# Moving VectorE's side jobs inside and behind the loop of a fused attention and mixture-of-experts kernel on eight cores

## The chip, the cores and the metric

One Trainium2 chip; the program runs on all 8 of its cores, each with a share of the output and no exchange between cores during the run. The time is the device time of one execution in microseconds (us), that of the slowest core. TensorE does the matrix products, ScalarE the activation functions and many copies out of PSUM, VectorE elementwise work and sums, GpSimd small work on SBUF, SyncE issues the transfers. Each engine works through its own list of instructions in order and waits on semaphores that the others raise.

## The reference, cut to what matters

```python
# 1024 tokens of 128 features; 16 heads of 64; 8 experts with 512 hidden units, capacity 128 tokens each
shift = silu(cond) @ W_ada.T + b_ada
h = layernorm(x, ln1_g, ln1_b) + shift
q, k, v = split(h @ Wqkv.T)                     # per head; layernorm of every head of q and k
q, k = layernorm(q, qn_g, qn_b), layernorm(k, kn_g, kn_b)
attn = softmax(q @ k.T / 8)                     # within a sequence of 32 tokens
x = x + (attn @ v) @ Wout.T
gate = softmax(x @ Wgate.T)                     # 1024 x 8
vals, idx = top_k(gate.T, 128)                  # each expert takes its 128 best tokens
g = layernorm(x[idx], mlp_g, mlp_b)
y = gelu(g @ fc1[e].T + b1[e]) @ fc2[e].T + b2[e]
x[idx] += vals * y
# then four feed-forward stages, each: layernorm, modulation, matmul, gelu, matmul, gated residual
# then graph attention with adj (own 4 sequences, 20 neighbours, 11 labels):
cond_adj = adj.sum(-1); mask = cond_adj > 0; label_bias = adj @ w_bias + b_bias
```

## The kernel before, in words

The 1024 tokens are 8 groups of 128 (4 sequences of 32). Each core has a rotation of the groups in which its own group is number 0. It needs the gate of all 1024 tokens, because an expert's 128 best are chosen among all of them, but everything else for its own 128 alone. So the loop of 8 passes (i = 0 to 7) computes queries, keys and the attention weights of all groups, and folds values, output and gate weights into small products for the logits. The loop is a software pipeline: in pass i, `queries_keys` of group i, `heads_T` and `scores` of group i-1, softmax, `folded_values` and `weights_T` of group i-2 and `logits` of group i-3 run side by side.

The order in which each engine does this is written out by hand, in four blocks (vector, scalar, tensor, gpsimd) of the one program. What the change and the prediction touch:

- **VectorE**, per pass: `maximum` and `less_max` of group i-2 (L716, L723), `scale_heads` of group i-1, blocks 2 and 3 (L694), `modulate` (L668), `square_sum` 0 (L686), `denominator` and `reciprocal` (L727, L732), `affine_second` of group i-1 (L709), `square_sum` 1, then the side jobs of this pass, `copy_u4` (L700), `scale_heads` 0, `square_sum` 2, `scale_heads` 1, `square_sum` 3.
- **Side jobs for the own group** on VectorE: `own_blocks` (L803, passes 3 and 4), `gate_probs(0)` (five small instructions, L752 to L765, the own group's probabilities, pass 4), `own_tokens` (L808 to L812, pass 6), `compare(0)` (L774, pass 6) and the normalized own tokens `xnm` (L843, pass 7). Behind the loop: `compare(1)` to `compare(7)`, which find for each own token how many tokens of a group beat it, and the sums over the adjacency, `cond` (L883), `vb` (L893) and `amask` (L895).
- **TensorE** has a bank of PSUM per pass for the own group's work (`own_first`, `own_second`). `own_first(i)` comes after `folded_values`, and waits until ScalarE and VectorE have read the transposed keys out of the banks (`t_copied`, `k_copied`; the latter is raised by `affine_second`). In pass 4 it also waits for `prob_done` of `gate_probs(0)`, in pass 7 for `xnm_done`. `queries_keys(g, 3)`, `scores`, `weights_T`, `own_second` and `transpose_h` are queued behind it.
- **ScalarE**, end of a pass: `square` 3, `copy_aT` of group i-2 (L498, waits for `weights_T`), `head_log(g, 1)` (L465, waits for `square_sum` 3), the copies of `own_second`; then `head_power(g, 1)` (L471) at the start of the next pass. `heads_T(g, 0)` on TensorE waits for `copy_aT` of group g-2, since both use the same banks; `scale_heads(g, 2)` on VectorE waits for `head_power(g, 1)`.
- **Behind the loop**, TensorE mixes the rest of groups 5 to 7 with the experts: `expert_first(e)` (L1227, into the hidden units), `hidden(e)` on ScalarE (gelu, L509, behind a table load L597), `expert_second(e)` (L1240). `count(g)` (L1215) adds up the comparisons of group g and waits for `compare(g)`; `count(0)` to `count(4)` are in front of `expert_first(6)`, the others behind `expert_second(4)`. From the counts VectorE forms the weights `wgt` (L886), and adds the eight weighted outputs to x one after the other (L903), the bias product (L1328) among them (L900). Then the first feed-forward stage begins (L911).

## Time and profile before

| | |
|---|---|
| median of 3 runs | 161.71 us (161.03 to 162.03) |
| the profiled execution | 161.31 us |
| its span, slowest core (0) | 159.2 us, mean granted clock 0.954 |
| the spans of the other cores | 154.2 to 158.9 us, clock 0.946 to 0.989 |
| busy: TensorE, VectorE, ScalarE, GpSimd | 139.2 (87%), 115.6 (73%), 101.8 (64%), 36.2 us (23%) |
| chain that ended last | PE 57%, DVE 23%, issue 7%, ACT 6%, DMA 5% |

The span runs from the first to the last instruction of a core; around it lie another 2.1 us of the execution. In the rows PE is TensorE, PEld its weight loads, DVE VectorE, ACT ScalarE, POOL GpSimd; L12 is line 12 of the kernel. PEclk is the granted TensorE clock as a share of full speed: 1.00 is 2.4 GHz, 0.50 is 1.2 GHz, and a number between them is the mean over a stretch that had both.

### The profile page before, as it was taken

What the parts mean: (1) busy time and instruction counts of PE and PEld (TensorE: products, weight loads), DVE (VectorE), ACT (ScalarE), POOL (GpSimd) and SP (SyncE); (2) the same over time, 40 slices, a digit from 0 to 9 for tenths busy, and PEclk for the clock granted to TensorE, in tenths of its full rate; (3) what the DMA queues carried; (4) which work ended last, traced back from release to release, by engine and by line L of the source; (5) the groups of instructions that cost most, each with busy time, mean ns of one, the idle gap of its engine ahead of it and who ended that gap; (6) DMA issues with size and microseconds to landing.
All of it is one profiled execution on the core that took longest, in us unless ns stands there. A gap on an engine that the chain in (4) does not pass through costs nothing.

```text
span 159.2 us, 4833 instructions; the slowest of 8 cores (154.2 to 159.2 us)
## 1 busy us (share of the span) xinstructions
PE 139.2 (87%) x1947; PEld 98.1 (62%) x1947; DVE 115.6 (73%) x258; ACT 101.8 (64%) x212; POOL 36.2 (23%) x58
## 2 busy tenths in 40 slices
PE   7679899998999829999998878975999988999982
PEld 5554677763656415666675347854999645568652
DVE  0577736968999997888869996889963734555494
ACT  3104538579796952896972976649966285767370
POOL 1529000899251070066023010200000200000000
PEclk9999975999999996999999999998799999999998
DMA  5999987000432600713400000000000000000000
GB/s 111 194 376 296 332 299 288 37 2 6 143 125 39 229 0 4 231 37 76 196 4 0 6 0 4 0 4 0 4 4 0 2 0 4 0 0 0 0 4 21
DMA packets 3934, 12.24 MB, mean 77 GB/s; under 512 B 700, under 2 KB 1224, under 8 KB 3784
## 3 DMA queue, kind: packets, MB, share of 16 engines
q1 hardware_dynamic: 3912, 11.93, 23.9%
q8 instruction: 16, 0.26, 0.8%
q14 instruction: 6, 0.05, 0.1%
HBM read 11.86 MB, written 0.07 MB: 75 GB/s over the span
## 4 chain that ended last, share of the span: by engine, by line
PE 57%; DVE 23%; issue 7%; ACT 6%; DMA 5%; POOL 1%; SPq 1%; DVEq 0%; ACTq 0%
PE PS_ALL L1013 12%; PE PS_ALL L1027 7%; PE PS_ALL L1240 6%; PE PS_ALL L1227 5%; DMA wqk<-in_wqk 5%; DVE ss L686 4%; DVE qkn L694 4%; PE PS_ALL L1039 4%; PE PS_ALL L1062 2%; DVE attnT_own L803 2%; PE PS_ALL L1099 2%; PE PS_ALL L1360 2%; PE PS_ALL L1369 1%; PE PS_ALL L1006 1%; PE PS_ALL L1205 1%
## 5 line engine op out<-in xcount | busy, mean ns | idle before, releaser
L1013 PE MATMUL PS_ALL<-wqk,hT 128*128 128x512 f32 x64 | 35.4, 645 | 1.1 <-DVE qkn L694 0.8
L694 DVE TENSOR_TENSOR qkn<-PS_ALL,rstd 128x512 f32<-128x512 f32 x32 | 21.2, 684 | 4.3 <-ACT rstd L471 4.3
L686 DVE TENSOR_REDUCE ss<-sq 128x8 f32<-128x512 f32 x32 | 21.8, 680 | 1.8 <-ACT sq L459 1.5
L459 ACT ACTIVATE sq<-PS_ALL 128x512 f32<-128x512 f32 x32 | 19.0, 597 | 5.5 <-PE PS_ALL L1013 5.2
L1027 PEld LDWEIGHTS PS_ALL<-early,qkn 128*128 128x128 f32 x128 | 15.3, 148 | 10.4 <-DVE qkn L694 5.5
L1027 PE MATMUL PS_ALL<-early,qkn 128*128 128x128 f32 x128 | 18.8, 286 | 2.1 <-DVE qkn L694 1.4
L487 ACT ACTIVATE kT<-PS_ALL,early 64x512 f32<-64x512 f32 x24 | 17.8, 773 | 0.2
L361 POOL TENSOR_TENSOR smx<-smx,rden 128x512 f32<-128x512 f32 x6 | 6.3, 1048 | 43.3 <-DVE rden L732 43.3
L1013 PEld LDWEIGHTS PS_ALL<-wqk,hT 128*128 128x128 f32 x64 | 10.9, 205 | 5.0 <-issue 3.9
L479 ACT ACTIVATE qT<-PS_ALL,early 128x512 f32<-128x512 f32 x16 | 11.7, 776 | 1.4 <-PE PS_ALL L1027 1.4
L1039 PEld LDWEIGHTS PS_ALL<-kT,qT 128*32 128x32 f32 x512 | 7.7, 112 | 6.5 <-issue 6.3
L509 ACT ACTIVATE hid<-PS_ALL,early 128x128 f32<-128x128 f32 x32 | 8.7, 369 | 2.7 <-PE PS_ALL L1227 2.7
L1006 PE MATMUL PS_ALL<-fc,early 128*128 128x512 f32 (+1 forms) x24 | 10.1, 508 | 0.0
L1240 PE MATMUL PS_ALL<-fc,hid 128*128 128x128 f32 x64 | 9.7, 300 | 0.3 <-ACT hid L509 0.3
L498 ACT COPY aT<-PS_ALL 128x512 f32<-128x512 f32 x8 | 4.7, 592 | 7.7 <-PE PS_ALL L1062 7.7
L709 DVE TENSOR_SCALAR kT<-PS_ALL,early 64x512 f32<-64x512 f32 x8 | 6.6, 820 | 4.2 <-PE PS_ALL L1027 3.9
L465 ACT ACTIVATE vpe<-ss,eps 128x16 f32<-128x16 f32 x16 | 4.9, 308 | 6.6 <-DVE ss L686 6.4
L1240 PEld LDWEIGHTS PS_ALL<-fc,hid 128*128 128x128 f32 x64 | 8.6, 209 | 0.7 <-issue 0.5
L1039 PE MATMUL PS_ALL<-kT,qT 128*32 128x64 f32 x512 | 9.0, 223 | 0.0
L1227 PE MATMUL PS_ALL<-gT,fc 128*128 128x128 f32 x64 | 8.8, 284 | 0.0
L774 DVE TENSOR_TENSOR cmp<-wout_nat,padj 128x1024 bf16<-128x1024 f32 x7 | 8.4, 1222 | 0.3
L1227 PEld LDWEIGHTS PS_ALL<-gT,fc 128*128 128x128 f32 x64 | 7.9, 197 | 0.1
(213 smaller groups left out, 258.0 us busy)
## 6 DMA issues: line engine op xcount, KB each, us to landing
fc<-in_fc SPq DMA_DIRECT2D x8, 512.0 KB, 4.8
mid_sb<-in_mid SPq DMA_DIRECT2D x1, 1666.0 KB, 17.8
wqk<-in_wqk SPq DMA_DIRECT2D x4, 256.0 KB, 7.8
rows_sb<-in_rows SPq DMA_DIRECT2D x1, 774.0 KB, 20.0
mid_sb<-in_mid SPq DMA_DIRECT2D x1, 512.0 KB, 9.0
wout_nat<-in_wout_nat SPq DMA_DIRECT2D x1, 512.0 KB, 9.8
wv_nat<-in_wv_nat SPq DMA_DIRECT2D x1, 512.0 KB, 12.2
wv<-in_wv SPq DMA_DIRECT2D x1, 512.0 KB, 13.0
```

The lines of the kernel that those rows point to most:

```text
L459: AC(sq[:, c % 2, :], qk_bank(c), ACT.Square).then_inc(sq_done, 1)
L479: AC(qT[:, rs, :], heads_bank(g, r).rearrange("p (r t) -> p r t", r=4), ACT.Identity, scale=col("qn_g"), bias=col("qn_b")).then_inc(t_copi ...
L487: last = AC(kT[hs, rs, :, par, :], heads_bank(g, r)[hs, :].rearrange("p (r b t) -> p r b t", r=4, t=N), ACT.Identity, scale=col("kn_g")[hs ...
L509: AC(hid[:, e % NHID, c, :], hid_bank(e)[:, P * c:P * (c + 1)], ACT.Gelu_apprx_tanh, bias=col(f"b1_{e}_{c}")).then_inc(hid_done, 1)
L686: V.tensor_reduce(ss[:, 8 * c:8 * (c + 1)], sq[:, c % 2, :].rearrange("p (h d) -> p h d", d=HD), AX.X, ALU.add).then_inc(ss_done, 1)
L694: V.tensor_tensor(heads(qkn[:, cs]), heads(qk_bank(c)), over(rstd[:, 8 * c:8 * (c + 1)], 8, HD), ALU.mult).then_inc(qkn_done, 1)
L1006: M(out[:, 0:width], ident, fc1[:, 0, 0:width], start=True, stop=True, skip_group_check=True)
L1013: M(qk_bank(c), hT[:, P * g:P * (g + 1)], wqk[:, CH * c:CH * (c + 1)], start=True, stop=True).then_inc(qk_mm, 1)
L1027: last = TR(heads_bank(g, r)[:, P * j:P * (j + 1)], qkn[:, CH * r + P * j:CH * r + P * (j + 1)], ident)
L1039: last = M(S0[bs, :].rearrange("p (u r m) -> p u r m", u=2, m=N)[:, :, r, :], qT[:, r, bs], kT[:, r, b, :, :], start=True, stop=True)
L1227: last = M(hid_bank(e)[:, P * c:P * (c + 1)], fc1[:, e, P * c:P * (c + 1)], gT[:, :], start=True, stop=True)
L1240: last = M(out_of(e), hid[:, e % NHID, c, :], fc2[:, e, c, :], start=(c == 0), stop=(c == DC - 1))
```

## The change

It changes only orders; no operation is added, removed or altered in size.

- VectorE in the loop: `gate_probs(0)` of pass 4 goes from behind `own_blocks` to right behind `square_sum` 0. The sums `cond` and `vb` and the mask `amask` come from behind the loop to the same place of pass 5. `own_tokens` of pass 6 goes from in front of the gate's maximum and `copy_u4` to behind `square_sum` 2. `xnm` of pass 7 goes to right in front of `square_sum` 0. `compare(0)` leaves the loop.
- VectorE behind the loop: `compare(0)` and `compare(1)` come after `copy_u4(7)`, which itself goes behind the last softmax; `compare(1)` was in front of `maximum(7)`. `gate_probs(2)`, `gate_logits(3)` and `gate_probs(3)` stand one comparison later or so. The bias product is added behind expert 5 instead of expert 6.
- ScalarE: `head_log(g, 1)` goes in front of `copy_aT`; in pass 1, `head_power(0, 1)` goes behind `square` 0 and `copy_modulation`.
- TensorE: in pass 1, `heads_T(0, 1)` goes in front of the first half of `fold_gate`, and `own_second(1)` in front of `scores(0)`. Behind the loop, `expert_first(0)` goes in front of `heads_T(7, 0)`, `logits(6)` in front of `expert_first(3)`, and the transpose of the weights and the bias product each one expert sooner.

```diff
@@ scalar
             for i in range(G):
                 g, g1, g2 = i, i - 1, i - 2
-                if g1 >= 0:
+                if g1 > 0:
                     head_power(g1, 1)
...
                 if i == 1:
                     copy_modulation()
+                    head_power(g1, 1)
...
                 square(g, 3)
+                head_log(g, 1)
                 if g2 >= 0:
                     copy_aT(g2)
-                head_log(g, 1)
@@ vector, loop
+                if i == 7:
+                    dve.wait_ge(rstd2_done, 1)
+                    V.tensor_scalar(xnm[:, :], x[:, 0, :], mv2[:, 0:1], rstd2[:, 0:1], ALU.subtract, ALU.mult).then_inc(xnm_done, 1)
                 square_sum(g, 0)
+                if i == 4:
+                    gate_probs(0)
+                if i == 5:
+                    dve.wait_ge(adj_done, 2)
+                    V.tensor_reduce(cond[:, :], adjf[:, :].rearrange("p (k l) -> p k l", l=L), AX.X, ALU.add).then_inc(cond_done, 1)
+                    V.tensor_reduce(vb[:, :], adjw[:, :].rearrange("p (k l) -> p k l", l=L), AX.X, ALU.add).then_inc(vb_done, 1)
+                    dve.wait_ge(cond_done, 1)
+                    V.tensor_scalar(amask[:, :], cond[:, :], 0.0, None, ALU.is_gt).then_inc(amask_done, 1)
...
                 if i in (3, 4):
                     own_blocks((2 * i - 6, 2 * i - 5))
-                if i == 4:
-                    gate_probs(0)
-                if i == 6:
-                    own_tokens()
-                    compare(0)
-                if i == 7:
-                    dve.wait_ge(rstd2_done, 1)
-                    V.tensor_scalar(xnm[:, :], x[:, 0, :], mv2[:, 0:1], rstd2[:, 0:1], ALU.subtract, ALU.mult).then_inc(xnm_done, 1)
...
                 scale_heads(g, 0)
                 square_sum(g, 2)
+                if i == 6:
+                    own_tokens()
                 scale_heads(g, 1)
                 square_sum(g, 3)
@@ vector, behind the loop
             gate_probs(1)
-            compare(1)
             maximum(G - 1)
             less_max(G - 1)
             dve.wait_ge(u4_mm, G)
             gate_logits(2)
-            copy_u4(G - 1)
             denominator(G - 1)
             reciprocal(G - 1)
             dve.wait_ge(rden_done, G)
             V.tensor_tensor(by_head(smx[:, :]), by_head(smx[:, :]), over(rden[:, :], H, N), ALU.mult).then_inc(attn_done, 1)
+            copy_u4(G - 1)
+            compare(0)
+            compare(1)
+            gate_probs(2)
             compare(2)
             compare(3)
-            gate_probs(2)
+            gate_logits(3)
             compare(4)
-            gate_logits(3)
             compare(5)
+            gate_probs(3)
             compare(6)
-            gate_probs(3)
             compare(7)
-            dve.wait_ge(adj_done, 2)
-            V.tensor_reduce(cond[:, :], adjf[:, :].rearrange("p (k l) -> p k l", l=L), AX.X, ALU.add).then_inc(cond_done, 1)
...
+            weigh(0, 0)
+            weigh(1, 1)
+            dve.wait_ge(wgtT_mm, 1)
+            V.tensor_copy(wgtT[:, :], WGT_T).then_inc(wgtT_done, 1)
+            for e in range(2, 6):
+                weigh(e, e)
+            dve.wait_ge(b2_mm, 1)
+            dve.wait_ge(comb_done, 6)
+            V.tensor_tensor(x[:, 0, :], x[:, 0, :], BIAS, ALU.add).then_inc(comb_done, 1)
+            weigh(7, 6)
+            weigh(8, 7)
@@ tensor, loop
                 if g1 >= 0:
                     heads_T(g1, 0)
+                    heads_T(g1, 1)
                 if i == 1:
                     fold_gate(range(4))
-                if g1 >= 0:
-                    heads_T(g1, 1)
...
+                if i == 1:
+                    own_second(i)
                 if g1 >= 0:
                     scores(g1)
                 if g2 >= 0:
                     weights_T(g2)
-                own_second(i)
+                if i > 1:
+                    own_second(i)
@@ tensor, behind the loop
+            expert_first(0)
             heads_T(G - 1, 0)
             heads_T(G - 1, 1)
-            expert_first(0)
...
             folded_values(G - 1)
+            logits(G - 2)
             expert_first(3)
-            logits(G - 2)
...
             expert_first(7)
-            expert_second(5)
             pe.wait_ge(wgt_done, 1)
             TR(WGT_T, wgt[:, :], ident).then_inc(wgtT_mm, 1)
-            expert_second(6)
+            expert_second(5)
             pe.wait_ge(wgtT_done, 1)
             M(BIAS, wgtT[:, :], b2[:, :], start=True, stop=True).then_inc(b2_mm, 1)
+            expert_second(6)
             expert_second(7)
```

`weigh(n, e)` waits for expert e's product (`fc2_mm`) and for n earlier additions, then adds that output, weighted, to x.

## Rows read from the trace of the kernel before

**Rows 1.** Windows of core 0: stretch, length, busy time per engine, PEclk, DMA share, GB/s
```profile
50.00:64.40 14.40, 10.65 (x175) 6.61 (x174) 12.88 (x27) 8.70 (x18) 2.80 (x7) 0.88 0.25 75
...
109.50:125.30 15.80, 15.49 (x203) 14.74 (x204) 11.26 (x30) 12.08 (x34) 0.65 (x2) 0.89 0.01 2
```

**Rows 2.** Timeline of VectorE, pass 3: start, length, engine, line, operation
```profile
41.11 0.68 DVE L716 TENSOR_REDUCE mx<-PS_ALL 128x16 f32<-128x512 f32 x1
...
46.98 1.42 DVE L803 STREAM_TRANSPOSE attnT_own<-attn_own 32x512 f32<-32x512 f32 x2
48.43 0.17 DVE L741 TENSOR_REDUCE gmax<-PS_ALL 128x1 f32<-128x8 f32 x1
...
51.30 0.68 DVE L716 TENSOR_REDUCE mx<-PS_ALL 128x16 f32<-128x512 f32 x1
```

**Rows 3.** Timeline of VectorE, passes 4 and 5; in brackets idle time before, and releaser
```profile
58.71 0.16 DVE L752 TENSOR_REDUCE gden<-gsub 128x1 f32<-128x8 f32 x1
...
59.71 0.29 DVE L700 COPY u<-PS_ALL 128x128 f32<-128x128 f32 x1
...
63.51 0.69 DVE L716 TENSOR_REDUCE mx<-PS_ALL 128x16 f32<-128x512 f32 x1
...
65.47 1.29 DVE L694 TENSOR_TENSOR qkn<-PS_ALL,rstd 128x512 f32<-128x512 f32 x2 [0.54 <-ACT rstd L471]
...
67.95 0.69 DVE L727 TENSOR_REDUCE den<-smx 128x16 f32<-128x512 f32 x1 [0.34 <-ACT smx L493]
...
68.95 0.82 DVE L709 TENSOR_SCALAR kT<-PS_ALL,early 64x512 f32<-64x512 f32 x1
```

**Rows 4.** Timeline of VectorE, pass 6
```profile
82.30 0.29 DVE L808 TENSOR_TENSOR x<-x,PS_ALL 128x128 f32<-128x128 f32 x1 [1.44 <-PE PS_ALL L1130]
...
83.05 1.21 DVE L774 TENSOR_TENSOR cmp<-wout_nat,wv 128x1024 bf16<-128x1024 f32 x1
84.18 0.18 DVE L741 TENSOR_REDUCE gmax<-PS_ALL 128x3 f32<-128x24 f32 x1
```

**Rows 5.** Timeline of TensorE, from pass 1 to the last expert
```profile
19.92 1.03 PE L1099 MATMUL PS_ALL<-early,wout_nat 128*128 128x8 f32 x8 [0.55 <-ACT ada_raw L538]
...
59.42 1.09 PE L1197 MATMUL PS_ALL<-early,prob 128*128 128x128 f32 x4 [3.16 <-DVE prob L758]
60.30 1.91 PE L1013 MATMUL PS_ALL<-wqk,hT 128*128 128x512 f32 x2
...
85.51 1.10 PE L1013 MATMUL PS_ALL<-wqk,hT 128*128 128x512 f32 x2 [0.77 <-DVE qkn L694]
...
93.12 0.30 PE L1134 MATMUL PS_ALL<-early,xnm 128*128 128x128 f32 x1 [1.10 <-DVE xnm L843]
...
108.52 0.66 PE L1062 MATMUL PS_ALL<-early,smx 128*128 128x128 f32 x4 [1.93 <-DVE smx L872]
...
124.06 1.16 PE L1240 MATMUL PS_ALL<-fc,hid 128*128 128x128 f32 x8
```

**Rows 6.** Timeline of ScalarE, end of pass 7
```profile
95.99 0.58 ACT L498 COPY aT<-PS_ALL 128x512 f32<-128x512 f32 x1 [1.02 <-PE PS_ALL L1062]
```

**Rows 7.** Timeline of VectorE behind the loop, to the last comparison and the counts
```profile
104.44 0.68 DVE L716 TENSOR_REDUCE mx<-PS_ALL 128x16 f32<-128x512 f32 x1
...
116.54 1.23 DVE L774 TENSOR_TENSOR cmp<-wout_nat,padj 128x1024 bf16<-128x1024 f32 x1
...
120.86 0.17 DVE L886 SCALAR_TENSOR_TENSOR wgt<-PS_ALL,prob 128x8 f32<-128x8 f32 x1 [2.58 <-PE PS_ALL L1215]
```

**Rows 8.** Timeline of VectorE, the weighted sum and the start of the next stage
```profile
123.77 0.60 DVE L893 TENSOR_REDUCE vb<-adjw 128x40 f32<-128x440 f32 x1
124.29 0.18 DVE L895 TENSOR_SCALAR amask<-cond 128x40 f32<-128x40 f32 x1
...
125.73 0.29 DVE L900 TENSOR_TENSOR x<-x,PS_ALL 128x128 f32<-128x128 f32 x1
...
126.86 0.30 DVE L911 BATCH_NORM_STATS2 fst<-x 128x6 f32<-128x128 f32 x1
```

More of the change, by code:

```diff
@@ L883, in _, with weigh @@
-            V.tensor_reduce(cond[:, :], adjf[:, :].rearrange("p (k l) -> p k l", l=L), AX.X, ALU.add).then_inc(cond_done, 1)
             dve.wait_ge(count_mm, 1)
             V.scalar_tensor_tensor(wgt[:, :], COUNT, float(CAP), prob[:, 0, :], ALU.is_lt, ALU.mult).then_inc(wgt_done, 1)
+            def weigh(n, e):
+                dve.wait_ge(fc2_mm, max(e + 1, 4))
+                need(dve, comb_done, n)
+                V.scalar_tensor_tensor(x[:, 0, :], out_of(e), wgt[:, e:e + 1], x[:, 0, :], ALU.mult, ALU.add).then_inc(comb_done, 1)
@@ L887, in _ @@
             dve.wait_ge(wgt_done, 1)
-            for e in range(E):
-                if e == 2:
-                    dve.wait_ge(wgtT_mm, 1)
-                    V.tensor_copy(wgtT[:, :], WGT_T).then_inc(wgtT_done, 1)
-                if e == 4:
-                    V.tensor_reduce(vb[:, :], adjw[:, :].rearrange("p (k l) -> p k l", l=L), AX.X, ALU.add).then_inc(vb_done, 1)
-                    dve.wait_ge(cond_done, 1)
-                    V.tensor_scalar(amask[:, :], cond[:, :], 0.0, None, ALU.is_gt).then_inc(amask_done, 1)
-                if e == E - 1:
-                    dve.wait_ge(b2_mm, 1)
-                    dve.wait_ge(comb_done, E - 1)
-                    V.tensor_tensor(x[:, 0, :], x[:, 0, :], BIAS, ALU.add).then_inc(comb_done, 1)
-                dve.wait_ge(fc2_mm, max(e + 1, 4))
-                need(dve, comb_done, e if e < E - 1 else E)
-                V.scalar_tensor_tensor(x[:, 0, :], out_of(e), wgt[:, e:e + 1], x[:, 0, :], ALU.mult, ALU.add).then_inc(comb_done, 1)
+            weigh(0, 0)
```

## The prediction

> **What bounds the kernel now.** I read the spans of the cores first, then the busy shares, the chain that ended last, and the timelines of TensorE and VectorE side by side, pass by pass. All cores show the same pattern, so core 0, the slowest, is followed. TensorE is busy 87% of the span and no transfer ends a wait behind the first 12 us, so the question is which TensorE waits remain and what VectorE's order has to do with them. They are few and large [rows 5]: 3.16 us before the own probabilities (pass 4), 0.77 at the start of pass 7, 1.10 before the own normalized tokens (pass 7), 1.93 before the last softmax weights, 0.55 in pass 1; two more in pass 7 and behind the loop, of 0.79 and 0.77, have no row in the list. All but that of pass 1 and the last are ended by VectorE, which is late because its side jobs stand ahead of what TensorE needs. The clock adds to it: 0.88 in the stretch of pass 4 and 0.89 in the experts' [rows 1]. A full-speed share of 0.88 over 14.4 us means 3.4 us at 1.2 GHz instead of 2.4 GHz, so 1.7 us lost; the other stretch comes to 1.7 us too.
>
> **A pass of VectorE** is the ruler. Pass 3 took 10.19 us from one maximum to the next, without a wait; in it the block transposes took 1.45 and the gate's maximum with its subtraction 0.29 [rows 2], so a pass without side jobs is 8.45. One of TensorE needs 9.0 to 10, by its timeline. Wherever VectorE's side jobs exceed about 1 us, VectorE sets the pace.
>
> **The change part by part.** The times are those of the profiled execution; each step gives how much earlier something happens.
>
> *Pass 1, TensorE.* The second head transpose fills most of the 0.55 us wait [rows 5] for the copy of the modulation: 0.45 earlier. The price, `scale_heads(0, 2)` 0.5 us later, falls into an idle stretch of VectorE of 3.9 us, and the folded values ahead of `scores(0)` delay the first maximum by 0.7, given back because the copy of the folded values no longer holds up ScalarE. Bounds: nothing, or 0.55.
>
> *Pass 4.* The five probability instructions take 1.00 us [rows 3], wherever they stand. Moved forward, `prob_done` comes at 55, and `own_first(4)` now waits for `affine_second` (`k_copied`), which is pushed back by the same 1.00 us to an end at 57.1, instead of 59.4 [rows 5]: 2.3 sooner. The pass on VectorE becomes 8.45 + 1.45 + 1.00 = 10.90, because its last `square_sum` no longer waits for products behind the probabilities; it was 63.51 − 51.30 = 12.21 [rows 2, 3]. That is 1.31; with the first step, pass 5 starts 1.76 earlier on VectorE, at 61.75.
>
> *Pass 5.* The adjacency sums now cost something. By start to start the two sums take 0.52 each (123.77 to 124.29) and the mask 0.18 at most [rows 8]: 1.22. They stand in front of `affine_second`, whose end releases TensorE. It started 68.95 − 63.51 = 5.44 after the start of the pass [rows 3]. Of that, 0.54 and 0.34 were waits for ScalarE; they mostly go, since the sums cover the exponentials, and some 0.25 is left for `head_power`, which now has the copy of aT and an own copy in front of it. New: 5.44 − 0.88 + 0.25 + 1.22 = 6.03, so 67.8 instead of 68.95: 1.15 of the 1.76 us survives. If the waits stay, only 0.3 does. TensorE then idles some 1.2 us here, where it did not before.
>
> The Trainium skill bears on this price (VectorE: DVE Perf Modes, "The DRAIN you can't avoid"): an operation does not start before the pipeline of the one before it has emptied, though a later section exempts instructions that nothing holds. If it held here, the sums would cost their full lengths, 0.60 + 0.60 + 0.18 = 1.38, and the result would be 0.16 us later. The trace disagrees: starts are 0.52 apart where the record is 0.60 long [rows 8], so the spacing is used.
>
> *Pass 6.* VectorE stood 1.44 us before the own tokens, then ran `compare(0)`, 1.13 by start to start [rows 4]; the maximum, `copy_u4`, both scalings and TensorE's next pass were queued behind. Behind `square_sum` 2, VectorE reaches the own tokens at about 81.4, and the product (ready at 82.3 − 1.15 = 81.1) is there. Both go: 1.15 + 1.44 + 1.13 = 3.7 earlier for VectorE at pass 7. The own tokens' 0.75 us (82.30 to 83.05) stay. TensorE loses its 0.77 wait [rows 5]: 1.9 earlier. The own layernorm on GpSimd has 4 us until `xnm` and is hidden.
>
> *Pass 7.* TensorE's 0.79 and 1.10 waits go too, as `xnm` is ready long before: 1.9 + 0.8 + 1.1 = 3.8 earlier at `own_first(7)`. VectorE's wait for the first rstd, so far covered by `xnm`, costs it 0.3, so 3.4.
>
> *Behind the loop.* `head_log` ahead of `copy_aT` saves VectorE 0.2 to 0.3 at `scale_heads(7, 2)`: 3.6 earlier. The 0.77 wait of TensorE is filled by `expert_first(0)`, but `scores(7)` waits for the key copies that follow from VectorE, so 3.6 counts there. The maximum of group 7 stood behind `compare(1)` until 104.44 [rows 7], though the scores were there at 103.6: another 0.8. So 4.4 earlier at the last softmax, at the gelu table load behind the gate's exponential, and at the first `expert_second`. `logits(6)` ahead of `expert_first(3)` is what lets the gate's exponential be in time.
>
> *Counts.* Now 8 comparisons instead of 6 stand between the last softmax and `count(7)`. The last ended at 117.68 [rows 7]; it ends at 117.7 − 4.4 + 2 × 1.14 = 115.6. TensorE wants it at 120.25 − 4.4 = 115.85. The old slack of 2.4 us becomes 0.3, just enough. 4.4 stays, and more isn't to be had: if the clock doesn't fall this time (a wait of about 1.3 in two pieces replaces 1.93), TensorE's 1.7 us are taken back by VectorE.
>
> *Weighted sum.* VectorE was behind: the last product was there at 124.06 + 1.16 = 125.22 [rows 5], the next stage began at 126.86 [rows 8]. Freed of the sums and mask and with the bias added before expert 6, only one addition of 0.36 us is left after that product: 125.22 + 0.06 + 0.38 = 125.66, so 1.2 earlier.
>
> **Sum.** 4.4 + 1.2 = 5.6 us. 161.31 − 5.6 = 155.7 for the profiled execution, whose time lies 0.4 below the median: 156.1 forecast for the median. The stages behind 126.86 are untouched.
>
> **The rivals.**
> *B, the clock or a copy takes part back.* TensorE now has waits of about 1 us in passes 4 and 5 each (for `copy_aT` too, now behind `head_log` and so behind `square_sum` 3: 0.31 for the logarithm and 0.58 for the copy [rows 6]). After 3.16 and 1.93 us of waiting the clock was down, after 1.10 not [rows 1, 5]. A fall in pass 5 or 6 costs what it cost in pass 4: 1.91 instead of 1.02 for two products of 512 columns [rows 5], 1.7 us in all; one to two: 157.8 to 159.5. The Trainium skill (TensorE: Matmul & The Clock Gate, Part 1) has the clock as two levels, with the lower one the default that activity releases. By that rule a stream with more small gaps is the more exposed one, which is this rival.
> *C, the comparisons become the bound.* If something in the 11 us behind the last softmax is 1 us slower than I have it (the third exponential waits for `logits(7)`), count 7 waits for VectorE; at most the two moved comparisons, 2.3, are lost: 157.1 to 158.4.
> *D, slower than before.* One chain: `square_sum` 3 → `head_log` → `copy_aT` (0.95) → two head transposes, products, third transposes (2.2) → `affine_second`. VectorE itself needs 4.4 to get there, so there is 1.2 us of room. It decides if TensorE's clock stays at 1.2 GHz: the 2.2 become 4.4, the own copy adds 0.5, the chain is 5.9, and each of five passes takes 1.5 longer: 156.1 + 7.5 = 163.6. Against it: the clock was at 1.00 in pass 7 in spite of waits of 0.77 to 1.10.
> *E, the clock recovers.* The lost 1.7 us of pass 4 lie under VectorE's pace, but the early stage, which differs by 3 us between cores, may gain from the filled wait: 154.
> *F, the wait only changes its name.* `k_copied` replaces `prob_done` in pass 4, the sums eat the rest in pass 5, and little is gained but the last step: 160.3.
>
> **Chances.** Forecast 0.52 (its own range 155 to 157); B 0.20; C 0.09; D 0.04; E 0.08; F 0.07. The range for 8 times in 10 leaves out most of D, F and the ends of B and E: 154.3 to 159.4. A measurement of this kernel tells about 1% from no change, 160.1 to 163.3: faster 0.88, same 0.08, slower 0.04.
>
> **What would show it.** On VectorE: passes of about 10.9, 10.1 and 9.9 us for 4 to 6; no wait at the own tokens; the last comparison ends about 2 us earlier, not 4. On TensorE: pass 4's wait before the own probabilities about 1 us and now ended by the keys' affine; a new one in pass 5; those of pass 7 gone. The wait of `wgt` for the counts falls from 2.58 [rows 7] to under 0.5. The next stage starts under 0.5 us after the last expert's product. It would be wrong if TensorE's clock falls in passes 5 to 7, or if the waits for `copy_aT` exceed 1.5 us.

## The result, and the profile after

| | before | changed |
|---|---|---|
| median of 4 runs each | 161.41 us (161.03 to 162.03) | 153.83 us (153.42 to 154.14) |
| the profiled execution | 161.31 us | 153.67 us |
| its span, slowest core | 159.2 us (core 0), clock 0.954 | 151.6 us (core 4), clock 0.996 |
| spans of all cores | 154.2 to 159.2 us | 149.5 to 151.6 us |

The ratio is 0.953, 95% interval 0.9479 to 0.9581. The direction was forecast, the size was not: 7.6 us in place of 5.6, and 0.5 us below the lower end of the range. The clock says most about it. In the profiled execution before, 0.011 to 0.054 of full speed was missing in the mean of a core; in that of the changed kernel it is 0.005 at most, in its other executions 0.014. (In some executions, that profiled before the change among them, one die is slower than the other at a lower clock; the counts of cores below leave these out, and where a median without them differs by more than 0.3 us from that of all, it stands behind it, called undisturbed.)

Windows of core 4 of the changed kernel, the slowest now (stretch, length, busy time per engine, PEclk, DMA share, GB/s): the first two lie in the early stage, the third answers to pass 4 and the last to the experts of [rows 1].
```profile
10.00:20.00 10.00, 8.06 (x38) 5.09 (x38) 7.79 (x15) 3.94 (x13) 4.02 (x3) 1.00 1.04 344
20.00:30.00 10.00, 9.44 (x117) 7.26 (x116) 8.27 (x22) 6.77 (x16) 3.48 (x5) 1.00 0.72 252
50.00:60.00 10.00, 8.64 (x172) 5.49 (x169) 9.64 (x21) 7.14 (x15) 2.81 (x7) 1.00 0.29 98
100.00:115.00 15.00, 13.52 (x203) 12.16 (x194) 13.77 (x29) 12.89 (x36) 0.00 (x0) 1.00 0.01 2
```
The same early stretch on core 0 of the kernel before, which the prediction had not looked at:
```profile
17.00:22.00 5.00, 4.45 (x28) 3.47 (x29) 3.76 (x7) 2.38 (x7) 0.00 (x0) 0.96 0.98 329
22.00:28.00 6.00, 6.00 (x20) 4.41 (x20) 2.66 (x11) 3.72 (x8) 0.00 (x0) 0.50 0.76 276
```
The wait of 0.55 us that stands first in [rows 5] ended at 19.92. From 22 to 28 the granted clock was 0.50, which is 1.2 GHz, for 6 us with TensorE busy throughout: 3 us of full-speed work lost, in a stretch where TensorE sets the pace. (The fall begins at 21.6.)

VectorE of the changed kernel, core 4, from pass 4 to the next stage (start, length, line, operation, idle time before it and releaser):
```profile
48.56 0.68 DVE L717 TENSOR_REDUCE mx<-PS_ALL 128x16 f32<-128x512 f32 x1
...
51.94 0.15 DVE L753 TENSOR_REDUCE gden<-gsub 128x1 f32<-128x8 f32 x1
...
59.56 0.68 DVE L717 TENSOR_REDUCE mx<-PS_ALL 128x16 f32<-128x512 f32 x1
...
63.14 0.60 DVE L833 TENSOR_REDUCE cond<-adjf 128x40 f32<-128x440 f32 x1
...
64.27 0.68 DVE L728 TENSOR_REDUCE den<-smx 128x16 f32<-128x512 f32 x1
...
65.26 0.82 DVE L710 TENSOR_SCALAR kT<-PS_ALL,early 64x512 f32<-64x512 f32 x1
...
79.23 0.29 DVE L809 TENSOR_TENSOR x<-x,PS_ALL 128x128 f32<-128x128 f32 x1
...
91.73 1.29 DVE L695 TENSOR_TENSOR qkn<-PS_ALL,rstd 128x512 f32<-128x512 f32 x2 [0.96 <-ACT rstd L471]
92.94 0.68 DVE L717 TENSOR_REDUCE mx<-PS_ALL 128x16 f32<-128x512 f32 x1
...
98.35 0.69 DVE L717 TENSOR_REDUCE mx<-PS_ALL 128x16 f32<-128x512 f32 x1 [0.55 <-PE PS_ALL L1046]
...
111.26 2.36 DVE L775 TENSOR_TENSOR cmp<-wout_nat,padj 128x1024 bf16<-128x1024 f32 x2
114.06 0.17 DVE L891 SCALAR_TENSOR_TENSOR wgt<-PS_ALL,prob 128x8 f32<-128x8 f32 x1 [0.45 <-PE PS_ALL L1222]
...
118.46 0.35 DVE L897 SCALAR_TENSOR_TENSOR x<-PS_ALL,wgt,x 128x128 f32<-128x128 f32 x1 [0.54 <-PE PS_ALL L1247]
118.85 0.29 DVE L918 BATCH_NORM_STATS2 fst<-x 128x6 f32<-128x128 f32 x1
```
The sums, the own tokens (without their 1.44 us) and the counts (0.45 in place of 2.58) stand where the prediction put them. So do the own probabilities, which are done 3.9 us after the start of pass 4.

TensorE of the same core, from pass 1 to the first feed-forward stage:
```profile
19.13 1.07 PE L1034 MATMUL PS_ALL<-early,qkn 128*128 128x128 f32 x8
20.07 1.03 PE L1106 MATMUL PS_ALL<-early,wout_nat 128*128 128x8 f32 x8
...
49.60 1.07 PE L1034 MATMUL PS_ALL<-early,qkn 128*128 128x128 f32 x8 [1.31 <-ACT aT L498]
...
54.72 0.62 PE L1204 MATMUL PS_ALL<-early,prob 128*128 128x128 f32 x4 [0.59 <-issue]
...
60.60 1.12 PE L1034 MATMUL PS_ALL<-early,qkn 128*128 128x128 f32 x8 [1.37 <-ACT aT L498]
...
66.18 1.09 PE L1212 MATMUL PS_ALL<-attnT_own,v_own 128*64 128x128 f32 x16 [0.89 <-ACT kT L487]
...
87.03 0.30 PE L1141 MATMUL PS_ALL<-early,xnm 128*128 128x128 f32 x1
...
102.29 0.66 PE L1069 MATMUL PS_ALL<-early,smx 128*128 128x128 f32 x4 [0.28 <-DVE smx L876]
...
118.99 1.99 PE L1013 MATMUL PS_ALL<-fc,early 128*128 128x512 f32 x4
120.81 0.27 PE L1365 MATMUL PS_ALL<-early,fxn 128*128 128x128 f32 x1
```
Pass 1 has no wait any more. Of the waits of 3.16, 0.77, 1.10 and 1.93 us [rows 5] a pause of 0.59, which no engine ends, and a wait of 0.28 are left. New are the two that the copy of aT ends (1.31 and 1.37), and one of 0.89 in pass 5 for the keys. A third wait for the copy of aT, in the head transposes behind the loop, is 0.97 and was 0.77.

The sum by VectorE's milestones, earlier by how much: once for the slowest cores (0 before, 4 now), once for two cores whose clock was 1.00 up to 50 us (4 before, 0 now). Core 4 before has one fall all the same, in pass 4.

| from → to | slowest cores | earlier by | other pair | earlier by | forecast |
|---|---|---|---|---|---|
| start → maximum of pass 3 | 41.11, 38.08 | 3.03 | 37.09, 36.51 | 0.58 | 0.45 |
| pass 3 → `wgt` | 79.75, 75.98 | 3.77 | 78.85, 75.53 | 3.32 | 3.95 |
| `wgt` → next stage | 6.00, 4.79 | 1.21 | 6.00, 4.79 | 1.21 | 1.2 |
| next stage → end of VectorE | 30.37, 30.75 | −0.38 | 30.35, 30.75 | −0.40 | 0 |
| all | 157.23, 149.60 | 7.63 | 152.29, 147.58 | 4.71 | 5.6 |

The two columns differ by 2.9 us, 2.45 of it in the first row, but the second is not free of the clock. Pass 4 took 12.21 us on core 0 of the kernel before and 12.26 on core 4, both with a fall in it. On core 1 of the same execution, with the same wait of 3.16 us but a clock of 1.00, it took 10.99:
```profile
49.00 0.68 DVE L716 TENSOR_REDUCE mx<-PS_ALL 128x16 f32<-128x512 f32 x1
...
59.99 0.69 DVE L716 TENSOR_REDUCE mx<-PS_ALL 128x16 f32<-128x512 f32 x1
```
```profile
50.00:60.00 10.00, 6.24 (x158) 3.91 (x157) 9.64 (x22) 6.89 (x13) 2.80 (x7) 1.00 0.17 67
```
Core 5 shows the same (11.00). Passes 4 and 5 together, to the maximum at 69.73 on core 1, took 20.7 us on cores 1 and 5, 22.2 to 22.3 on cores 0 and 4, and take 21.3 in the changed kernel: without a fall, its order makes them half a microsecond longer.

The early stage can be measured apart from its start, from the six products of 512 columns at 12 to 13 us to the maximum of pass 3. With the old orders it took 25.4 us on the cores whose clock stayed up (2, 4 and 7), 28.06 on core 0, where it fell at 21.6; in the changed kernel it takes 24.6 on every core. The orders are worth 0.8 there, the fall 2.6.

An estimate from these stretches and the last one (from the maximum of group 7 to `wgt`, 15.4 us on cores 4 and 7 before, 16.4 on core 0 with a fall in it): of the 7.6 us on the slowest cores some 5.1 are clock (2.6 early, 1.5 in passes 4 and 5, 1.0 behind the loop). The same sum over stretches without a fall gives 3.4 for the orders alone. What exceeds 7.6 in this sum went to a later start of core 4 (0.4) and a pause in its pass 6 (0.4). The 4.7 of the second column is the same 3.4 and 1.5 of clock, less 0.2 of start.

### The profile page after: what moved, and what is told of

The parts are those of the page before. It is cut to its first block, busy times and chain, and to the rows that moved or that the text cites. A ratio compares the mean times of both kernels' runs of the same rounds, so it can differ in the third digit from the quotient of the medians.

```text
span 151.6 us, 4833 instructions; the slowest of 8 cores (149.5 to 151.6 us)
## 1 busy us (share of the span) xinstructions
PE 134.3 (89%) x1947; PEld 95.0 (63%) x1947; DVE 115.6 (76%) x258; ACT 100.8 (67%) x212; POOL 35.4 (23%) x58
## 4 chain that ended last, share of the span: by engine, by line
PE 38%; DVE 26%; issue 11%; ACT 9%; POOL 8%; DMA 5%; SPq 1%; DVEq 0%; ACTq 0%
PE PS_ALL L1020 8%; DMA wqk<-in_wqk 5%; DVE cmp L775 4%; DVE ss L687 4%; PE PS_ALL L1034 4%; DVE qkn L695 3%; ACT kT L487 3%; PE PS_ALL L1013 3%; POOL x L365 3%; PE PS_ALL L1046 2%; PE PS_ALL L1247 2%; DVE attnT_own L804 2%; PE PS_ALL L1369 2%; PE PS_ALL L1069 2%; PE PS_ALL L1137 2%
## 5 line engine op out<-in xcount | busy, mean ns | idle before, releaser
L1020 PE MATMUL PS_ALL<-wqk,hT 128*128 128x512 f32 x64 | 32.7, 601 | 0.4 <-POOL wqk L374 0.2
L1034 PEld LDWEIGHTS PS_ALL<-early,qkn 128*128 128x128 f32 x128 | 14.3, 142 | 12.4 <-issue 8.7
L1034 PE MATMUL PS_ALL<-early,qkn 128*128 128x128 f32 x128 | 17.8, 276 | 3.8 <-ACT aT L498 3.6
L1020 PEld LDWEIGHTS PS_ALL<-wqk,hT 128*128 128x128 f32 x64 | 10.1, 191 | 3.5 <-issue 2.3
L1247 PE MATMUL PS_ALL<-fc,hid 128*128 128x128 f32 x64 | 8.6, 279 | 0.5 <-ACT hid L509 0.5
L1247 PEld LDWEIGHTS PS_ALL<-fc,hid 128*128 128x128 f32 x64 | 7.7, 192 | 0.9 <-issue 0.8
L728 DVE TENSOR_REDUCE den<-smx 128x16 f32<-128x512 f32 x8 | 5.5, 682 | 1.3 <-ACT smx L493 1.3
```

Source lines behind the costliest of these rows:

```text
L1020: M(qk_bank(c), hT[:, P * g:P * (g + 1)], wqk[:, CH * c:CH * (c + 1)], start=True, stop=True).then_inc(qk_mm, 1)
L1034: last = TR(heads_bank(g, r)[:, P * j:P * (j + 1)], qkn[:, CH * r + P * j:CH * r + P * (j + 1)], ident)
L1247: last = M(out_of(e), hid[:, e % NHID, c, :], fc2[:, e, c, :], start=(c == 0), stop=(c == DC - 1))
```

## The experiments

"Lost to the clock" below is (1 − mean granted clock) × span of a core: the full-speed work that it did not do, some of it hidden under VectorE. It is counted over all executions and cores of a kernel. The kernel before lost 7.9 us on the slowest core in the mean, and 3 us or more on 136 of 184 cores; the changed kernel 1.2 to 1.3 us, and 3 us or more on 0 of 56. Medians set side by side without a word are of the same chip.

That count says how much a core lost, not where. The profiled executions show the place, and all 16 of them together give the plainest result. The wait of 0.55 us in pass 1 stands open in four kernels (the one before, VectorE's order alone, the changed kernel with the old pass 1, and with the old half of it that has the wait). On 9 of their 32 cores the granted clock falls to 0.50 between 0.6 and 1.8 us behind it. In the other twelve, which have the wait filled or gone, no core of 96 falls there. A second kind of early fall, beginning between 27.5 and 31 us, stands in both: on 7 of the 32 cores and 8 of the 96. No experiment took away what that one follows.

**The pass-1 orders alone, in the kernel before.**
```diff
-                if g1 >= 0:
+                if g1 > 0:
                     head_power(g1, 1)
...
                     heads_T(g1, 0)
+                    heads_T(g1, 1)
                 if i == 1:
                     fold_gate(range(4))
...
+                if i == 1:
+                    own_second(i)
                 if g1 >= 0:
                     scores(g1)
```


> The kernel before with only the edits of pass 1 (TensorE's second head transpose ahead of the first half of the folded gate, folded values ahead of the scores, ScalarE's power behind the copy of the modulation). Theory 1, the wait of 0.55 us in pass 1 of the kernel before is what the fall of TensorE's clock at 20 to 30 us follows: the granted clock from 20 to 30 us is 1.00 on all cores (it was 0.66 to 0.95 on five of them) and the slowest core gains 2.3 to 3.0 us: 158.4 to 159.1. Theory 2, the step is worth only its own 0.45 us as I forecast, and the clock was a chance of that execution: 161.0, low stretches as before.


160.16 us against 162.25 (undisturbed 161.56); ratio 0.9878 (0.9836 to 0.9921), a gain of 1.3 to 2.7 us. That is more than 0.45, and less than theory 1 had, since the late stretches keep their falls. Core 2:
```profile
50.00:60.00 10.00, 6.84 (x155) 4.41 (x154) 8.46 (x19) 5.04 (x10) 2.80 (x7) 0.83 0.01 4
100.00:110.00 10.00, 7.47 (x145) 6.08 (x145) 8.72 (x20) 7.73 (x23) 0.00 (x0) 0.84 0.01 2
```
From 20 to 30 us the clock was below 1.00 on 1 of 8 cores, in the kernel before on 5. That one fall begins at 28.8, so none is left right behind the place of the wait, where the kernel before has 3 (cores 0, 3 and 5).

**Two unused transposes in that wait, in the kernel before.**
```diff
                 if i == 1:
+                    for _ in range(2):
+                        M(tb(0)[:, 0:P], ident, ident, start=True, stop=True, skip_group_check=True)
                     fold_gate(range(4))
```


> The kernel before with two matrix products of 128 columns, whose result nobody reads, put into TensorE's wait of 0.55 us in pass 1; no order is changed. Theory 1 (the clock falls behind this wait): clock 1.00 from 20 to 30 us on all cores, and nearly all of the gain of the pass 1 edits less their own 0.45 us: 159 to 159.5. Theory 2 (the order itself, or the folded values ahead of the scores, brought the early gain): low stretches stay, 161.4 within 0.5.


160.82 against 162.25 (undisturbed 160.43 against 161.56); 0.9965 (0.9901 to 1.0028). Falls from 20 to 30 on 2 of 8 cores instead of 5, both beginning at 28 us or later, but no certain gain, and neither theory's range was met: passes 4 and 5 and the experts lose as before, and set the slowest core. The time decides nothing.

**The changed kernel with the old pass 1** (the first diff undone).


> The changed kernel with pass 1 in the old order. Theory 1: the low clock of 20 to 30 us comes back on some cores, the spread of the cores' spans widens from 2 to 4 or 5 us, and the time is 156 to 156.8, where my forecast had it. Theory 2: 154.3.


157.57, where the changed kernel has 153.97: 3.6 us, 0.8 more than theory 1 had at most. 9 of 24 cores lose 3 us or more, the slowest 5.3; the three cores at a clock of 1.000 have spans of 150.5 to 152.2 us, against 149.5 to 151.6 in the changed kernel. Core 4, in the early stage:
```profile
18.92 1.03 PE L1105 MATMUL PS_ALL<-early,wout_nat 128*128 128x8 f32 x8 [0.55 <-ACT ada_raw L538]
19.80 0.70 PE L1033 MATMUL PS_ALL<-early,qkn 128*128 128x128 f32 x4
20.30 1.92 PE L1019 MATMUL PS_ALL<-wqk,hT 128*128 128x512 f32 x2
```
```profile
20.00:30.00 10.00, 10.00 (x99) 7.08 (x97) 5.48 (x17) 5.61 (x11) 2.16 (x3) 0.66 0.85 282
```
The products that begin 1.38 us behind the wait, two of 512 columns, take 1.92 us; core 0, with the same wait at the same time, took 1.02 and kept 1.00. The same code falls on some cores and not on others; the time of the chip is the slowest of the eight.

**VectorE's order alone, in the kernel before** (the two VectorE parts of the change).


> The kernel before with VectorE's whole new order and nothing else. By my terms it brings all but the early 0.45, the 0.2 of the logarithm, the filled wait in front of the last head transposes and a part of the last 1.2 us (the bias product is still behind expert 6 on TensorE): 4 us, 157.4. If theory 1 holds for pass 1, the low clock at 20 to 30 us stays and the time is 157 to 158. A rival: the new order of ScalarE and TensorE behind the loop matters little, and what is missing to the changed kernel (153.8) is only the early 2.5 to 3 us: 156.5.


158.99 against 162.25 (undisturbed 161.56); 0.9805 (0.9734 to 0.9876), above the expected range. From 50 to 70 us the clock is 1.00 on all eight cores, which only 2 of 8 had before. (In all profiled kernels with the wait of 3.16 us, 14 of 24 cores fall between 54 and 60 us; of the thirteen with VectorE's new order, no core of 104.) But from 100 to 110 it is low on 5. Core 1:
```profile
50.00:60.00 10.00, 7.84 (x167) 5.20 (x167) 9.64 (x21) 7.17 (x15) 2.80 (x7) 1.00 0.30 90
...
100.00:110.00 10.00, 7.92 (x77) 7.18 (x77) 9.75 (x19) 9.69 (x26) 0.00 (x0) 0.66 0.01 2
```
```profile
101.85 0.83 PE L1068 MATMUL PS_ALL<-early,smx 128*128 128x128 f32 x4 [1.72 <-DVE smx L875]
103.04 2.04 PE L1246 MATMUL PS_ALL<-fc,hid 128*128 128x128 f32 x8 [0.36 <-ACT hid L509]
```
Behind 1.72 us of waiting an expert takes 2.04 us instead of 1.13. TensorE's part of the change brings this wait down to 0.28: it is 0.28 too where ScalarE's logarithm is put back, below.

**The changed kernel once more.**


> The changed kernel once more, on the chip of its variants: 153.8 within 0.8; time lost to the low clock (one minus the granted clock, times the span) of the slowest core 1 to 2 us, where the kernel before loses 7 to 8.


153.97 (ratio 0.9473, 0.9396 to 0.955), 0 of 24 cores at 3 us.

**The logarithm behind the copy of aT again**, in the changed kernel.
```diff
                 square(g, 3)
-                head_log(g, 1)
                 if g2 >= 0:
                     copy_aT(g2)
+                head_log(g, 1)
```


> The changed kernel with ScalarE's logarithm again behind the copy of aT. TensorE's waits for that copy in passes 3, 4 and behind the loop (1.31, 1.37 and 0.97 us) go. My reading, VectorE sets the pace there: no gain from it, and the scaling behind the loop 0.2 later, so within 0.3 of the changed kernel. Rival: those waits cost something, since the pass 3 of the changed kernel is 0.3 longer than before: 0.3 to 0.8 faster.


152.89 against 153.97; ratio 0.9445 (0.9367 to 0.9522). Undoing this part gains 1 us by the medians, above both expectations; the intervals of the two ratios overlap, since one of its four executions took 154.52 with a core that lost 3.4 us to the clock. The traces are closer: from the maximum of pass 3 to `wgt` the cores without a pause take 74.8 us instead of 75.5, so 0.8 us. ScalarE at the end of pass 4, core 0, changed kernel first, then this one:
```profile
58.11 0.31 ACT L465 ACTIVATE vpe<-ss,eps 128x16 f32<-128x16 f32 x1 [2.15 <-DVE ss L687]
58.32 0.57 ACT L498 COPY aT<-PS_ALL 128x512 f32<-128x512 f32 x1
```
```profile
57.32 0.59 ACT L498 COPY aT<-PS_ALL 128x512 f32<-128x512 f32 x1 [0.33 <-PE PS_ALL L1069]
...
59.14 0.31 ACT L465 ACTIVATE vpe<-ss,eps 128x16 f32<-128x16 f32 x1 [1.23 <-DVE ss L687]
```
In the changed kernel the finished aT lies behind a logarithm that waits 2.15 us for VectorE. With the copy first it runs in the gap, and TensorE's wait in pass 5 is 0.94 instead of 1.37, and for another copy of ScalarE's. Even VectorE's wait for the last rstd, which the order was to shorten, is smaller with it undone: 0.62 us instead of 0.96, again on core 0 of each.

**One filler product instead of two ahead of the first feed-forward stage** (`stay_busy(bank(2), 1)`), in the changed kernel.


> The changed kernel with one instead of two of the dummy products that keep TensorE busy ahead of the first feed-forward stage. They run 1.99 us from 118.99 and hold the transpose of the normalized tokens back until 120.81, though the tokens are there at 120.3; before they were late enough to hide. The stage's first transpose comes 0.4 us sooner: 0.4 us faster. Rival: the gap lets the clock fall in the first stage, 1 us slower.


153.86 against 153.97, not to be told apart by the medians, where 0.4 was expected. The trace shows the part: next stage → end 30.37 us, as before the change, instead of 30.75, since the transpose again waits for its input:
```profile
118.39 1.12 PE L1013 MATMUL PS_ALL<-fc,early 128*128 128x512 f32 x2
119.75 0.33 PE L1365 MATMUL PS_ALL<-early,fxn 128*128 128x128 f32 x1 [0.24 <-DVE fxn L922]
```

**Pass 6 and 7 of VectorE as before** (own tokens, then `compare(0)`, ahead of the gate's maximum; `xnm` behind `square_sum` 1), in the changed kernel.


> The changed kernel with the own tokens, compare(0) and the normalized own tokens at their old places of VectorE's order; everything else as changed. My terms: pass 6 of VectorE 2.6 us longer (its wait of 1.44 for the own product and the comparison of 1.13), TensorE waits again in pass 7, and one comparison of 1.14 less behind the loop, where the comparisons are the bound: about 1.5 slower, 155.3. Rival: TensorE's waits bring a low clock back, 2.5 to 3.5 slower, 156.5 to 157.


156.45 against 153.97: 2.5 us, which is the rival's price and not the 1.5 of the terms. Pass 6 on VectorE takes 13.6 us again. The waits return, and with them, on 2 of 8 cores, a clock of 0.83 from 80 to 90. From the maximum of pass 3 to `wgt` those two take 78.7 us, the six others 77.5 to 77.6, the changed kernel 75.5: 2.0 us without a fall, 3.1 with one. Core 4:
```profile
81.31 1.10 PE L1020 MATMUL PS_ALL<-wqk,hT 128*128 128x512 f32 x2 [0.77 <-DVE qkn L695]
83.91 1.74 PE L1034 MATMUL PS_ALL<-early,qkn 128*128 128x128 f32 x8 [1.50 <-ACT aT L498]
```

**The two halves of pass 1.** Only `heads_T(0, 1)` and `head_power` as before, which brings back the wait:


> The changed kernel, of pass 1 only the two head transposes and ScalarE's power in the old order (the folded values stay ahead of the scores): the wait of 0.55 us for the copy of the modulation is back. If this wait is what the low clock from 20 to 30 us follows, that stretch is below 1.00 on two to five cores and the time is 156.5 to 157.6, as with all of pass 1 undone (157.6). If the other half, the scores' wait, is: 154.0 to 154.5 with a clock of 1.00.


Only `own_second(1)` behind `scores(0)` again:


> The changed kernel, of pass 1 only the scores ahead of the folded values again: TensorE waits 0.6 us for the copy of the keys in front of the scores. If only the earlier wait matters: 153.9 to 154.3, clock 1.00. If this one does: the clock falls from 25 to 35 us on several cores, 156 or more.


156.5 and 154.08. The half with the wait is worth 2.4 us. The other one is worth nothing that the median shows (153.97 for the changed kernel, on another chip); in the early stage of the traces it is 0.15 us of the 0.8, the half with the wait 0.65 without a fall. 10 of 32 cores lose 3 us or more with the first, 0 of 32 with the second. The second has a new wait of 0.61 us at 24.67, ahead of `scores(0)`, and the clock stays up behind it. (All of pass 1 undone cost 3.6, more than its halves together: its slowest cores lost 5.1 to 5.6 us to the clock, those of the half with the wait 3.4 to 3.7.)

**The old pass 1 with the two unused transposes in its wait**, in the changed kernel.


> The changed kernel with all of pass 1 in the old order (157.6 without more) and two unread products of 128 columns in TensorE's wait of 0.55 us. If the idle time itself is what the clock answers to, fewer cores have the low stretch and the time is 155 to 156; the slowest core loses 2 to 3 us to the clock instead of 5.3. If it is something else about the order, 157.6 stays.


The clock did what the theory says: 1 of 32 cores loses 3 us or more. The time hardly did: 156.51 (undisturbed 156.03), above the 155 to 156 that was expected. 0.75 us went behind the loop. TensorE and VectorE of core 0:
```profile
99.58 0.23 PE L1087 MATMUL PS_ALL<-u,aT 128*32 128x8 f32 x3 [0.55 <-issue]
```
```profile
99.92 0.18 DVE L741 TENSOR_REDUCE gmax<-PS_ALL 128x3 f32<-128x24 f32 x1 [1.20 <-PE PS_ALL L1087]
```
TensorE pauses 0.55 us inside the logits, with no releaser; in the changed kernel this wait of VectorE is 0.47. The two added products had moved the pause, it seemed. Two more runs asked for that.

**The same filler with the length of TensorE's list kept**: two of the seven products that only keep TensorE busy ahead of the loop are taken out.
```diff
-            for _ in range(7):
+            for _ in range(5):
                 M(S1[:, 0:2 * P].rearrange("p (r t) -> p r t", t=P), ident, ...)
```


> The changed kernel with the old order of pass 1 and two unused transposes in its wait, as before; in front of the loop two of the seven products that only keep TensorE busy are taken out, so that TensorE's list has the same length as without the two. T1 (the wait of 0.55 us brings the clock falls of 20 to 30 us, and the 0.75 us that the run with the filler lost behind the loop came from a pause of TensorE's own that the two added products moved from the fourth expert into the logits): the clock stays at 1.00 in 20 to 30 us on all but at most one or two of the cores, the pause without a releaser stands in the fourth expert's first product again and no longer in the logits, VectorE waits 0.5 us for the logits instead of 1.20, and the median is 154.4 to 155.6 us, 1 to 2 above the changed kernel. T2 (the filler costs those 0.75 us in another way, or the falls come with the old order, whatever stands in the wait): 156.3 us or more.


154.69 (ratio 0.9564, 0.9529 to 0.9598). Core 0:
```profile
17.63 0.61 PE L1271 MATMUL PS_ALL<-early 128*128 128x128 f32 x4
18.35 1.03 PE L1105 MATMUL PS_ALL<-early,wout_nat 128*128 128x8 f32 x8
...
99.00 1.05 PE L1233 MATMUL PS_ALL<-gT,fc 128*128 128x128 f32 x7 [0.23 <-issue]
```
```profile
98.58 0.18 DVE L741 TENSOR_REDUCE gmax<-PS_ALL 128x3 f32<-128x24 f32 x1 [0.46 <-PE PS_ALL L1087]
```
The first row has the two added products; those behind them, which waited 0.55 us before, start without a wait. The pause is back in the expert's products, the logits come in 0.46. The old pass 1 with its wait filled stands within 1 us of the changed kernel, and with the wait open it stood at 157.57; both of these are of another chip. 1 of 48 cores loses 3 us or more.

**The changed kernel with nine such products instead of seven.**


> The changed kernel with nine instead of seven products that only keep TensorE busy in front of the loop: the list of TensorE is longer by two products from there on, and pass 1 keeps its new order. T1 (the pause without a releaser moves with the number of instructions): it stands inside the logits of the sixth group, VectorE waits 1.2 us for them, and the median is 0.6 to 1.2 us above the changed kernel, 154.5 to 155.1. T2 (the pause belongs to the expert's product or to the old pass 1): the same as the changed kernel, 153.8 to 154.1.


155.58 (0.9612, 0.9575 to 0.9649), some 1.6 us above the changed kernel, which ran on another chip; the clock is 1.00 on all cores up to 140 us. Core 7:
```profile
98.58 0.23 PE L1088 MATMUL PS_ALL<-u,aT 128*32 128x8 f32 x3 [0.57 <-issue]
```
```profile
98.92 0.18 DVE L742 TENSOR_REDUCE gmax<-PS_ALL 128x3 f32<-128x24 f32 x1 [1.22 <-PE PS_ALL L1088]
```
This pause moves with the number of instructions ahead of it, pass 1 untouched. That is 0.75 of the 1.6, which is above the expected range. On the slowest core of the profile another pause that no engine ends, 1.35 us in pass 6, is most of the rest; three cores of the changed kernel have one there too, of 0.36 to 0.63.

**Both mendings together** (the logarithm behind the copy, one filler product).


> The changed kernel with the logarithm behind the copy of aT again (152.9 in its own run, against 154.0) and one dummy product instead of two ahead of the first feed-forward stage (153.9, where the trace of the changed kernel shows 0.43 us of delay). Both act at different places and should add: 152.3 to 152.6.


152.78 us, ratio 0.9386 (0.9262 to 0.951), 0.2 above the expected range: the fastest of all, 1.3 below the kernel with the old order of `scores(0)` on the same chip (154.08), and not to be told from the logarithm's own run (152.89, another chip).

## Why the prediction was right in direction and too small

**Wrong: "Pass 1, TensorE", 0.45 earlier, "Bounds: nothing, or 0.55".** The term took a wait of 0.55 us for worth at most 0.55 us. Undone in the changed kernel it costs 3.6, its half with the wait 2.4, alone in the kernel before it brings 1.3 to 2.7, and by the milestones of the slowest cores it was 3.03, in spite of a start 0.4 us later. Where the clock had not fallen before, the early stage became 0.8 shorter (25.4 to 24.6), so the order itself was somewhat undersized too. The rest is the clock, which falls right behind that wait on some cores: on 9 of 32 in the traces with the wait open, on 0 of 96 without it. By the times it is the same: the wait open, 9 of 24 and 10 of 32 cores lose 3 us or more; in the changed kernel, 0 of 56; filled with useless work, 1 of 48 and 1 of 32. The row of the wait was read [rows 5], but not the clock behind it: the prediction looked for a low clock only in the two stretches that it suspected [rows 1]. Rival E named the mechanism, "the early stage, which differs by 3 us between cores, may gain from the filled wait: 154", and got 0.08. The table of the spans spoke for more: 154.2 us at a clock of 0.989 and 159.2 at 0.954 for the same program. The slowest core could win back up to 5 us by keeping the others' clock, and 5.1 is what the estimate above has for it. That the forecast of 5.6 was only 2 us short is luck in part: the orders it priced gave 3.4, and 1.3 of its sum, for pass 4, was clock under another name.

**Right in its size by luck: "Pass 4".** It took 11.00 us (10.90 forecast, 12.21 before). But the old order took 10.99 and 11.00 on cores 1 and 5, where the clock stayed up, so moving the probabilities gained VectorE nothing by itself. The last `square_sum`, which the prediction had waiting "for products behind the probabilities", waited 1.09 us on core 0, behind products at 1.2 GHz, and not at all on core 1. TensorE did get its own products sooner, 6.16 us after the start of the pass instead of 8.12, and with the wait of 3.16 went the falls: that is the 1.2 us. The sentence "All cores show the same pattern, so core 0, the slowest, is followed" is where this was lost, and rival E's "lie under VectorE's pace" has the same fault, as the fall cost VectorE 1.5 us in passes 4 and 5.

**Right: passes 5 and 6.** Pass 5 took 10.28 and pass 6 11.10 to 11.76; by the terms these were 10.0 + 0.6 and 13.53 − 1.44 − 1.13 = 10.96, while the list of signs, with 10.1 and 9.9, did not follow the terms. The sums and the mask came to 64.27 − 63.14 = 1.13 (1.22), and the keys' affine started 5.70 after the pass (6.03). Pass 6 was 13.53 on core 0, so 2.4 of the 2.57 of its two terms came. That it costs 2.5 to undo them is no second proof, as that has a fall on two cores and a comparison less behind the loop in it.

**Right: behind the loop, but for its first term.** `maximum(7)` follows `maximum(6)` by 5.41 us instead of 6.17, 0.76 (0.8). The weighted sum gave 1.21 (1.2). The last comparison ended at 113.62, 4.15 earlier, and not 2: the early stage had given 2.6 more. The slack of the counts, 0.3 in the sum, came out as a wait of TensorE of 0.30 us for the last comparison, so rival C stood at its threshold. The clock had a part here as well: before, 1.0 us of this stretch on core 0 was a fall in the experts, where the prediction had that taken back by VectorE.

**Wrong: "`head_log` ahead of `copy_aT` saves VectorE 0.2 to 0.3".** It costs 0.8 us by the traces and 1 by the medians. The copy was rightly seen to lie behind `square_sum` 3 now, but as a risk of rival B only. In the sum it belonged with a minus: TensorE's head transposes, which need the banks of aT, wait 1.31 and 1.37 us.

**Not priced: the stage behind 126.86 "untouched".** TensorE used to reach its two filler products early; with the weighted sum shorter they end at 120.81, while `fxn` is ready at 120.30. This costs 0.38 us.

**The rivals.** B did not happen in its half of the clock: behind waits of 1.31 and 1.37 us it stayed at 1.00 on all cores. Its half of the copy did, with the 0.8 to 1 us above. The fall of passes 4 and 5 went with the wait of 3.16 (VectorE's order alone shows it). That of the experts stood on 6 of 8 cores in the kernel before, with the 1.93, and on 5 of 8 with VectorE's order alone, with 1.72; with TensorE's new order too it stood on 1 of 96. No run changed this wait alone. The Trainium skill (TensorE: Matmul & The Clock Gate, Part 1) has two clock levels with the lower one for an idle engine; the levels agree with the rows (0.50 and 1.02 to 1.92 us for the same two products), and the stream of passes 4 and 5, with more small gaps than before, was not the more exposed one.

**What stays open.** Why 0.55 us is enough at 19 us, when 0.61 at 24.67 and 1.37 at 59 are not. On most cores the early stage has another wait ahead of it, 0.2 to 2 us at 11 to 13; no run took that one away. What the falls at 28 to 31 us follow, which the changed kernel's variants show too, is open as well. And which cores fall differs from run to run: no run here says what picks them.

## What to carry to other kernels

Ahead of pricing a wait of TensorE, read the granted clock of the 10 us behind it, on all cores: the wait costs its length or, where the clock falls behind it, several times that, and on eight cores the time is that of the one that fell. If identical cores differ by several per cent with different mean clocks, that difference is a term of the sum, and a stretch that looks long on the slowest core is first compared with the same stretch on a core whose clock stayed up. A filler changes the length of an engine's list, so keep the count when a filler is the experiment; and don't put an instruction that waits for another engine ahead of a copy whose input is already there.

## What the runs showed of the hardware that was not expected

- A wait of 0.55 us in front of small matmuls is followed by 1.2 GHz within 1.8 us on 9 of 32 cores, in one case for 6 us with TensorE busy throughout; with the wait filled or gone, on none of 96.
- TensorE has pauses of 0.2 to 1.35 us that no engine ends. One of them follows the count of instructions ahead of it: two more unused products moved it some four products forward, from an expert into the logits, and cost 0.75 us. Others stayed at their products (0.46 us at 33, 0.59 in pass 4). The profile's page lists a queue for instructions (16 packets, 0.26 MB), so the fetching of instructions may be the cause; no run shows it.
